# Residual join of a recurrent layer in four bank-sized pieces, with a wait per bank for the transposes of the state

**Profile.** The page is one execution under the profiler, slowest core; times in us unless marked ns, Lnnn a source line. Parts: engine busy times, 40 slices in busy tenths (PEclk is TensorE's granted clock), DMA queues, the critical chain, the costliest instruction groups (busy, mean ns, idle before and its releaser), DMA issues.

```text
span 3106.3 us, 55429 instructions; the slowest of 8 cores (3046.7 to 3106.3 us)
## 1 busy us (share of the span) xinstructions
PE 2997.1 (96%) x21060; PEld 2092.9 (67%) x21060; DVE 1643.9 (53%) x2353; ACT 1191.2 (38%) x1871; POOL 324.1 (10%) x518
## 2 busy tenths in 40 slices
PE   6999999988989999999999999999999999999997
PEld 5888888877878854877878778784444444444443
DVE  3355555765766647323667667222544544454454
ACT  4445555544544366554545445331111111111111
POOL 0011111111111111111111111110000000000000
PEclk8889999999999999999999999999999999999999
DMA  8789888888777878565666774219332332333231
GB/s 284 240 229 275 271 251 238 250 210 235 232 222 202 244 259 243 176 170 138 183 190 183 194 200 140 70 56 327 132 116 105 122 118 97 110 126 117 105 116 68
DMA packets 295496, 562.60 MB, mean 181 GB/s; under 512 B 141760, under 2 KB 187968, under 8 KB 281152
## 3 DMA queue, kind: packets, MB, share of 16 engines
q1 hardware_dynamic: 259360, 399.64, 44.9%
q0 software_dynamic: 35872, 159.40, 15.4%
HBM read 372.85 MB, written 154.66 MB: 170 GB/s over the span
## 4 chain that ended last, share of the span: by engine, by line
PE 76%; DMA 9%; DVE 6%; issue 3%; SPq 2%; ACT 2%; POOL 1%; DVEq 0%; ACTq 0%; POOLq 0%
PE psB L1001 15%; PE psA L1001 15%; PE psA L920 13%; PE psA L985 11%; PE psB L985 10%; PE psA L958 7%; DMA xnT<-xn 3%; PE psB L958 3%; DMA slab<-wfc 3%; PE psB L944 2%; SPq L772 1%; DVE st L1064 1%; DVE st L1012 1%; DVE xr L1079 1%; DMA pc<-h_s 1%
## 5 line engine op out<-in xcount | busy, mean ns | idle before, releaser
L920 PE MATMUL psA<-xnT,wt 128*128 128x256 bf16 x8192 | 951.1, 280 | 24.9 <-DMA xnT<-xn 20.9
L920 PEld LDWEIGHTS psA<-xnT,wt 128*128 128x128 bf16 x8192 | 820.6, 100 | 138.6 <-issue 27.0
L1056 DVE TENSOR_TENSOR_SCAN hTr<-gt,hTr 128x256 f32<-128x256 f32 x246 | 181.1, 741 | 355.4 <-ACT hTr L1345 354.5
L1001 PE MATMUL psA<-w,hs 128*128 128x512 fp8e4 x1600 | 351.2, 379 | 1.7 <-DVE hs L1224 1.7
L1001 PE MATMUL psB<-w,hs 128*128 128x512 fp8e4 x1600 | 351.2, 379 | 0.0
L1001 PEld LDWEIGHTS psA<-w,hs 128*128 128x128 bf16 x1600 | 156.5, 98 | 190.7 <-issue 2.2
L1001 PEld LDWEIGHTS psB<-w,hs 128*128 128x128 bf16 x1600 | 156.5, 98 | 188.8
L958 PE MATMUL psA<-xn1T,wq 128*128 128x512 bf16 x1088 | 237.8, 379 | 1.9 <-ACT zb L1418 1.9
L1340 ACT ACTIVATE gt<-psA,bT_sb 128x256 f32<-128x256 f32 x256 | 120.1, 469 | 300.6 <-PE psA L920 283.8
L1363 ACT ACTIVATE slab<-slab 128x1024 f32<-128x1024 f32 x160 | 168.4, 1053 | 105.3 <-DMA slab<-wfc 88.8
L985 PE MATMUL psA<-xn1T,wq 128*128 128x256 bf16 x1792 | 206.2, 273 | 1.3 <-ACT zb L1397 0.9
(11 more groups left out here) (110 smaller groups left out, 3262.7 us busy)
## 6 DMA issues: line engine op xcount, KB each, us to landing
slab<-wfc SPq DMA_DIRECT2D x160, 512.0 KB, 6.9
slab<-wpj SPq DMA_DIRECT2D x160, 512.0 KB, 4.9
pc<-h_s SPq DMA_DIRECT2D x64, 640.0 KB, 5.7
h_s<-hst_b POOLq DMA_DIRECT2D x140, 256.0 KB, 3.3
xr<-x POOLq DMA_DIRECT2D x32, 1024.0 KB, 9.9
x_s<-xr POOLq DMA_DIRECT2D x32, 1024.0 KB, 8.8
xb<-x_s SPq DMA_DIRECT2D x64, 512.0 KB, 4.8
out<-xb POOLq DMA_DIRECT2D x62, 512.0 KB, 3.3
```

The lines of the kernel that those rows point to most:

```text
L920: mm = e.matmul(bank[:, role * CHA:(role + 1) * CHA], wt[:, j, role, ct * P:(ct + 1) * P], xnT[k % 2][:, ct, :], start=(ct == 0), stop=(ct ...
L1001: mm = e.matmul(bank, rows[:, ht, :], w7[m, c][:, ht, :], start=(ht == 0), stop=(ht == HH - 1))
L1056: e.tensor_tensor_scan(out=hidden(k, j, 0, CHA), data0=gt[(nth - 1) % 2][:, :], data1=hidden(k, j, 0, CHA), initial=init, op0=ALU.mult, op ...
```

**Starting point.**

- time, median of 3 runs: 3096.24 us (3083.94 to 3321.19)
- the profiled execution: its own time, and the span of its slowest core: 3107.81 us, 3106.3 us
- spans of the 8 cores: 3046.7 to 3106.3 us
- TensorE (PE) busy, share of the span: 2997.1 us, 96%
- VectorE (DVE) busy: 1643.9 us, 53%
- ScalarE (ACT) busy: 1191.2 us, 38%
- the recurrent layer on the slowest core: about the first 1125 us

**Computes.**

```python
def layernorm(x, eps=1e-5):
    m, v = mean(x, -1), var(x, -1)
    return (x - m) / sqrt(v + eps)

def recurrent(x, W, b):                       # W: [4096, 2048]
    gates, values = split(x @ W.T + b, 2, axis=-1)
    gates, values = sigmoid(gates), tanh(values)
    # hidden[t] = gates[t] * hidden[t-1] + values[t], along the sequence
    return associative_scan(gates, values)

def ffn(x, w_fc, w_proj):                     # H = 5120
    h = square(relu(x @ ternarize(w_fc).T))
    return h @ ternarize(w_proj).T

x = x + layernorm(recurrent(layernorm(x), W, b))
x = x + layernorm(ffn(layernorm(x), w_fc, w_proj))
```

**Modification.** The join becomes four operations of 512 columns, one for each bank of `psB`; with the small operation ahead of them each join now counts 5 on its semaphore `s_join` instead of 2. Transpose j of the next half chunk waits for the piece of its own bank (j // 4) instead of for the whole join. The statistics of `stats2`, which were four operations of 512 columns behind a wait for transpose 15, now wait each for the last transpose of its own bank. All other waits on the join still wait for all of it.

```diff
                         if (k, tt) != (0, 0):
-                            p.wait_ge(s_join, 2 * w("join", *((k, 0) if tt else (k - 1, TA - 1))))
+                            before = (k, 0) if tt else (k - 1, TA - 1)
+                            p.wait_ge(s_join, 5 * (w("join", *before) - 1) + 2 + j // 4)
                         p.wait_ge(d_const, 32)
                         e.transpose(psB[:, j * P:(j + 1) * P], hidden(k, j, tt * P, (tt + 1) * P), id32[:, :]
                                     ).then_inc(s_trans, 1)
...
                     elif what == "stats2":
                         k, tt = at
                         first = 6 * (w("stats2", k, tt) - 1)
-                        p.wait_ge(s_trans, w("trans", k, tt, NP - 1))
                         for j in range(4):
+                            p.wait_ge(s_trans, w("trans", k, tt, 4 * j + 3))
                             e.bn_stats(st2[:, 6 * j:6 * j + 6], psB[:, 512 * j:512 * j + 512]).then_inc(s_stats2, 1)
...
                         p.wait_ge(d_xr[other], 16 if other else 16 * xr_nth(k, tt))
-                        e.scalar_tensor_tensor(
-                            out=buf[:, :], in0=psB[:, :], scalar=s1["rs2"][:, :], in1=buf[:, :],
-                            op0=ALU.mult, op1=ALU.add).then_inc(s_join, 1)
+                        for j in range(4):
+                            c = slice(512 * j, 512 * j + 512)
+                            e.scalar_tensor_tensor(
+                                out=buf[:, c], in0=psB[:, c], scalar=s1["rs2"][:, :], in1=buf[:, c],
+                                op0=ALU.mult, op1=ALU.add).then_inc(s_join, 1)
```

**Forecast.** TensorE was taken to bound the recurrent stage. Perhaps 18 us less wait for the join, half of the gain lost to the wait for the transposed input, was netted as 3096 - 11 = about 3085 us, range 3062 to 3106.

**Outcome.** Faster: a run takes 0.56% less time than it did.

The kernel with the change takes 3081.89 us (median of 12 runs, 3064.01 to 3344.23); the kernel before, in the same sessions, 3092.30 us (12 runs). The ratio of the compared runs is 0.9944 (95% interval 0.9925 to 0.9963): about 17 us less, 0.0056 x 3092 (11 to 23 us). The profiled execution took 3074.13 us, its cores 3049.1 to 3072.6 us (before: 3107.81 us, 3046.7 to 3106.3 us).

What follows compares the result with a forecast made beforehand.

Steps and rivals of the forecast that it cites:

- What bounds the stage: Recurrent stage, first 1125 us of the slowest core: TensorE sets the pace, busy 276.75 of 300.00 us; VectorE 198.07.
- Share saved in one wait: TensorE transposes waiting for the join: nine end near 2.2 rather than 3.8 us, saving 1.6 us; all sixteen about 1.3 us.
- four pieces take 0.1 us more than one: Join on VectorE: cut in four it grows by only some 0.1 us, 3 us over 32 joins.
- Half of the gain lost to the next wait: TensorE running ahead meets the transposed input by DMA earlier; half of the gain goes to that wait, 20.9 us before.
- its 18 us: TensorE's wait for the join: twenty waits averaging 1.7 us, capped at 1.3 to 1.6 us each, give back perhaps 18 us.
- The sum: Whole kernel: 3096 - 11 = about 3085 us, after half of the gain goes to the wait for the transposed input.
- The way to the other side: Later join end delays state scans and input normalization; whole gain and 10 us more go to transposed-input waits: 3106 us.

**Why the prediction was right, and where its sum was not.**

**The main cause.** The kernel is about 17 us faster because the transposes are let go bank by bank. From the 1601st product matmul of the recurrent stage to its last (817.2 us per core before, 796.9 us after, means of the eight cores of one execution, as all numbers per core here) TensorE's wait for the join fell from 20.1 to 6.3 us. With this wait alone put back (pieces and statistics by bank kept), it was 19.0 us and the time 0.999 of that before (0.9948 to 1.0032); with the early release kept and the statistics at the end, 7.4 us and 0.9948 (0.9906 to 0.9991). The mean span of the cores was 4.1 us (plus or minus 7.2) and 18.5 us (plus or minus 6.9) below that before, and between these two kernels 14.5 us (plus or minus 7.9).

**What bounds the stage: right.** TensorE was said to set the pace there. Its own work at full clock hardly changed (767.7 and 769.3 us per core), and the time that it lost less to idling and to its clock is what the stage became shorter by.

**Share saved in one wait: right in kind, a little too large.** The prediction had a nine-transpose episode end 1.6 us earlier. Measured in one episode of each kernel: 2.52 us after the join's start, against 3.84 us before, so 1.3 us. The estimate that four pieces take 0.1 us more than one was wrong: 2.72 us against 2.35 us, 0.37 us more in each of 32 joins. It was drawn from statistics on the same banks, four of which take 2.46 us, and not from the join's own operation. It cost nothing that shows: with the four pieces but the whole wait the time was 0.999 of that before. The Trainium skill, in "Advanced Engine Details and Errata", section "The Read-Write Bubble", says that the memory's latency is exposed between instructions; the four pieces (0.66 us a step, (2.72 - 0.74) / 3, where a quarter of the whole is 0.59 us) agree in direction.

**Half of the gain lost to the next wait: wrong.** This is the step that failed. The prediction let half of its 18 us go because a TensorE that runs ahead would wait longer for the transposed input. That wait was 15.4 us per core before and 14.4 us after, and 9.4 to 15.3 us with one part undone or with two pieces, in one execution each. The normalization and the transposing load of the next rows hang on the same order of work, whose pace TensorE sets, so they would move ahead with it; that explanation is argued from the code, the number is measured.

**A term left out: the clock.** TensorE's granted clock falls to 0.50 (1.2 GHz) after some of these waits, as after the idle 3.81 us at 859 us on core 1, and then its work takes longer: sixteen transposes 3.30 us there, of which the first ran ahead of the fall, instead of 1.94 us. The Trainium skill, in "TensorE: Matmul & The Clock Gate", section "HAM oscillation — how this bites in real kernels", says of a kernel that waits for data again and again that its clock falls at each wait and that the price is paid each time; the stretch at 859 us agrees, though not every wait here was followed by a fall. This cost went from 13.9 to 6.8 us per core, a third of the 20.3 us that the stage gained. Put down to the wait that each fall came with, 6.4 us of it hung on the join before and 1.5 us after, so 4.9 us of the 7.1 us are the join's; with the whole wait put back it was 4.1 us, with two pieces 2.3 us. The rest, 7.5 to 5.3 us, hangs on the wait for the input and is not shown to come from the change.

**The sum.** Half of 18 us is 9 us; the prediction took off 11 us and names no term for the other 2. Measured are about 17 us (11 to 23). Its 18 us for the wait came from one core, the slowest: from 0 to 1130 us the wait fell by 24.5 us on that core (34.4 to 9.9), in the mean of the cores by 15.0 us (28.6 to 13.6). That 18 us without the loss is near the measured 17 us is luck, as it holds nothing for the clock. The range, 3062 to 3106 us, would also have held the time without any change (3092.30 us), so that it came true says little.

In the profiled executions 13.8 us from the wait, 7.1 us from the clock and 1.0 us from the input, less 1.6 us of longer work, shorten the stage from its 1601st matmul by 20.3 us. What lies ahead of that matmul was another 9.1 us shorter (253.1 to 244.0 us), of which the execution before owed some to a granted clock of 0.81 on four cores between about 45 and 205 us: on the other four cores it is 4.6 us (247.0 to 242.4). Behind the stage the profiled execution after was 7.6 us longer (2018.3 against 2010.6 us per core). In it TensorE waited 2.5 us more for ScalarE and 3.0 us more for VectorE, and lost 2.8 us more to a lower granted clock. A kernel with the join in two pieces, nearly as early at the stage's end (1043.4 us against 1040.9 us), had no such loss (2008.8 us), so it is not simply the price of coming earlier; what brought it stays open.

**The way to the other side: it didn't come.** Scans and the normalization were to be pushed back by a later end of the join and so the wait for the input was to grow by more than the gain; that wait did not grow.

**What to carry to other kernels.**

When one engine refills a buffer that another drains in one long operation, cut the drain along the units in which it is refilled (here PSUM banks) and let each refill wait for its own unit; half the pieces bought a gain that could not be told from that of all, at less added time. Price a wait of TensorE by its idle time and by the granted clock of the stretch behind it. Don't book a loss to the next wait in line unless its producer really runs independently of the engine that gets faster. Take the size of a wait from all cores and not from the slowest alone.

**What the runs showed of the hardware.**

The clock fell to 0.50 after idles of TensorE shorter than the 3.81 us at 859 us on core 1, too. Core 5 before, the timeline of TensorE, then stretches with the granted clock behind the POOL column:

```profile
274.64 2.51 PE L944 MATMUL psB<-id_sb,hTr 128*128 128x128 f32 x16 [1.95 <-DVE xr L1079]
```

```profile
266.00:275.00 9.00, 7.05 (x66) 6.13 (x64) 7.27 (x11) 5.02 (x13) 0.97 (x1) 1.00 1.01 223
276.00:279.00 3.00, 3.00 (x16) 2.34 (x15) 2.72 (x7) 0.27 (x1) 0.58 (x1) 0.50 0.88 153
280.00:286.00 6.00, 6.00 (x57) 5.37 (x56) 3.10 (x5) 5.26 (x9) 0.00 (x0) 1.00 1.02 345
```

The work at 0.50 came behind an idle of 1.95 us, yet one of 2.21 us, ahead of 556.16 us on core 1 before, left the granted clock at 1.00, with nine transposes in 1.34 us. Whether a given wait costs the clock as well can't be read from its length alone. Core 1 before, the stretch around that wait:

```profile
554.00:560.00 6.00, 3.84 (x33) 3.46 (x34) 5.72 (x10) 1.88 (x3) 0.65 (x2) 1.00 1.11 378
```

TensorE writing one bank of `psB` did not slow VectorE reading another. Over all cores after, the 395 pieces of the join that had transposes beside them for more than 0.2 us took 742 ns in the median and 748 ns at most, the other 629 pieces 743 and 753 ns. On core 7 the 128 pieces took 739 to 752 ns after, and as long in the kernel whose transposes wait for all four pieces, so that none runs beside a piece:

```profile
L1082 DVE SCALAR_TENSOR_TENSOR xr<-psB,s,xr x128: 740/744/752, 153.9 to 1145.9; 128x512 f32<-128x512 f32 x128
```

The Trainium skill, in "PSUM — Partial Sum Buffer", section "PSUM bank collisions raise a hardware error", says that two engines on different banks run clean beside each other, that is, without a collision; of their time it says nothing, and there the medians show no difference.
